# Merging the closing norm and store into the end of six local-attention layers, and scaling q and k on GpSimd

### Which function is being tuned?

```python
def ffn_layer(x, g, bln, W1, b1, W2, b2):
    mu = x.mean(-1, keepdims=True)
    var = ((x - mu) ** 2).mean(-1, keepdims=True)
    xn = (x - mu) / jnp.sqrt(var + 1e-05) * g + bln
    hg = xn @ W1 + b1
    a, gate = jnp.split(hg, 2, -1)
    return a * jax.nn.gelu(gate, approximate=False) @ W2 + b2
...
# attention: q = l2norm(q) * qs, k = l2norm(k) * ksc, rotary, window of 32 looking one window back
for i in range(DEPTH):          # 6
    x = attn_layer(shift_tokens(x), Wqkv[i], q_scale[i], k_scale[i], Wo[i]) + x
    x = ffn_layer(shift_tokens(x), ln_g[i], ln_b[i], W1[i], b1[i], W2[i], b2[i]) + x
...
x = _layernorm(x3 + local_layers(x3), axis=-1)
```

### What was edited?

GpSimd multiplies q and k together by their inverse norms; the exponential takes no scale, its bias is the negated maximum itself, and the small bias multiplication is gone. The store phase is gone. At the end of the local layers the last chunk's feed-forward is written anew: it uses several PSUM banks, shifts its tokens by copies on ScalarE and VectorE, centers with one matrix, and applies Gelu to each third as it comes. The closing norm's centering (of x3 and x, summed in PSUM), squares, variances, roots (logarithm and exponential), transposes and the output transfers are interleaved with it. Each layer loads one vector more.

```diff
+        CEN_B, VAR_B, DOWN0_B, GATE_B, VAL_B, DOWN_B = 7, 6, 2, (2, 3, 6), (7, 2, 3), 6
+        FC_B, FV_B, FT_B = (0, 1, 7, 3), (4, 5, 2, 6), (4, 5, 0, 1)
...
+                sp.dma_start(VEC[:, 2:3], ln_g[bass.ds(l, 1), :].rearrange("a p -> p a")).then_inc(d.ffn, 16)
...
-            shift(ALL_CHUNKS - 1, CHUNKS - 1)
+            for b in range(CHUNKS):
+                sp.wait_ge(e.fkept, b + 1)
+                sp.dma_start(out[0, CH * b:CH * (b + 1), :].rearrange("(t p) f -> p t f", p=P),
+                             y_tok[:, 4 * b:4 * b + 4, :]).then_inc(e.stored, 16)
+            sp.wait_ge(e.stored, 16 * CHUNKS)
...
-                tb = TB[:, par, GD:2 * GD].rearrange("p (h e) -> p h e", e=DH)
-                pool.tensor_tensor(tb, tb, A[:, g, GH:2 * GH].unsqueeze(2).to_broadcast([P, GH, DH]), ALU.mult).then_inc(s.scaled, 1)
-
-            def bias(G, par, g):
-                need(pool, s.maxed, G + 1)
-                need(pool, s.exped, G - 1)
-                pool.tensor_tensor(NB[:, par, :], NM[:, par, :], A[:, g, 0:GH], ALU.mult).then_inc(s.biased, 1)
+                tb = TB[:, par, :].rearrange("p (h e) -> p h e", e=DH)
+                pool.tensor_tensor(tb, tb, A[:, g, :].unsqueeze(2).to_broadcast([P, 2 * GH, DH]), ALU.mult).then_inc(s.scaled, 1)
...
-                if within(G + 2):
-                    bias(G + 2, g % 2, (g + 2) % 4)
...
-            for p in range(PIECES):
-                piece(p, LAST)
-                piece_left(p, LAST)
-            down(ALL_CHUNKS - 1)
+            def final_center(b):
+                pe.matmul(bank(FC_B[b]), c.center[:, :], x3[:, CH * b:CH * (b + 1)], start=True, stop=False)
+                if b == 2:
+                    pe.wait_ge(e.done0, 1)
+                if b == 3:
+                    pe.wait_ge(e.done, 1)
+                pe.matmul(bank(FC_B[b]), c.center[:, :], cols(c.xa, b), start=False, stop=True).then_inc(e.fc, 1)
+
+            def final_var(b):
+                pe.wait_ge(e.fsq, b + 1)
+                pe.matmul(bank(FV_B[b]), c.avg[:, :], FS[:, b, :], start=True, stop=True).then_inc(e.fv, 1)
+
+            def final_turn(b):
+                pe.wait_ge(e.fout, b + 1)
+                for i in range(4):
+                    m = pe.transpose(c.ps[:, FT_B[b], P * i:P * (i + 1)], FS[:, b, P * i:P * (i + 1)], c.ident[:, :])
+                m.then_inc(e.ft, 1)
+
+            pe.wait_ge(s.roped, ALL_GROUPS)
+            pe.wait_ge(s.ffn_done, END - 1)
+            final_center(0)
+            pe.wait_ge(e.shifted, 2)
+            pe.matmul(bank(CEN_B), c.center[:, :], XS2[:, :], start=True, stop=True).then_inc(e.cen, 1)
+            final_center(1)
+            pe.wait_ge(e.sq, 1)
+            pe.matmul(bank(VAR_B), c.avg[:, :], TR[:, 0, :], start=True, stop=True).then_inc(e.var, 1)
+            pe.wait_ge(s.gated, END * 3)
+            for j, (h0, w) in enumerate(HPART):
+                m = pe.matmul(bank(DOWN0_B), W2[0:w, j, :], H[0:w, j, :], start=(j == 0), stop=(j == 2))
+            m.then_inc(e.down0, 1)
+            final_var(0)
+            final_var(1)
+            pe.wait_ge(e.affined, 1)
+            for j, (h0, w) in enumerate(HPART):
+                if j == 0:
+                    pe.wait_ge(e.done0, 1)
+                if j == 2:
+                    pe.wait_ge(e.log, 1)
+                pe.matmul(bank(GATE_B[j])[0:w, :], W1[:, HID + h0:HID + h0 + w], XN[:, :], start=True, stop=True).then_inc(e.gate, 1)
+            for j, (h0, w) in enumerate(HPART):
+                if j > 0:
+                    pe.wait_ge(e.gelu, j)
+                pe.matmul(bank(VAL_B[j])[0:w, :], W1[:, h0:h0 + w], XN[:, :], start=True, stop=True).then_inc(e.val, 1)
+            pe.wait_ge(e.gelu, 3)
+            for j, (h0, w) in enumerate(HPART):
+                pe.wait_ge(e.h, j + 1)
+                m = pe.matmul(bank(DOWN_B), W2[0:w, j, :], H[0:w, j, :], start=(j == 0), stop=(j == 2))
+            m.then_inc(e.down, 1)
+            final_center(2)
+            final_var(2)
+            final_turn(0)
+            final_center(3)
+            final_turn(1)
+            final_var(3)
+            final_turn(2)
+            final_turn(3)
...
             def exps(G, par, g):
-                need(act, s.biased, G + 1)
+                need(act, s.maxed, G + 1)
                 need(act, s.p_turned, G - 1)
                 for h in range(GH):
                     m = act.activation(PR[:, par, h, :], s_bank[:, h % 2, (h // 2) * SPAN:(h // 2 + 1) * SPAN], ACT.Exp,
-                                       scale=A[:, g, h:h + 1], bias=NB[:, par, h:h + 1])
+                                       bias=NM[:, par, h:h + 1])
                 m.then_inc(s.exped, 1)
...
+            def final_square(b):
+                act.wait_ge(e.fc, b + 1)
+                act.activation(FS[:, b, :], bank(FC_B[b]), ACT.Square).then_inc(e.fsq, 1)
+
+            def final_root(b):
+                act.wait_ge(e.fv, b + 1)
+                act.activation(FR[:, b, :], bank(FV_B[b]), ACT.Ln, bias=c.eps5[:, 0:1]).then_inc(e.flog, 1)
+                act.wait_ge(e.flog, b + 1)
+                act.activation(FR[:, b, :], FR[:, b, :], ACT.Exp, scale=-0.5).then_inc(e.froot, 1)
+
+            act.wait_ge(s.resid, ALL_TILES)
+            act.wait_ge(s.ln_centered, END)
+            act.activation(XS2[0:64, :], c.xb[0:64, CH * (CHUNKS - 1) + 1:CH * CHUNKS + 1], ACT.Copy).then_inc(e.shifted, 1)
+            act.wait_ge(e.cen, 1)
+            act.activation(TR[:, 0, :], bank(CEN_B), ACT.Square).then_inc(e.sq, 1)
+            final_square(0)
+            act.wait_ge(e.var, 1)
+            act.activation(TR[:, 1, :], bank(VAR_B), ACT.Ln, bias=c.eps5[:, 0:1]).then_inc(e.log, 1)
+            act.wait_ge(e.log, 1)
+            act.activation(TR[:, 1, :], TR[:, 1, :], ACT.Exp, scale=-0.5).then_inc(e.root, 1)
+            final_square(1)
+            act.wait_ge(d.ffn, END_LOAD)
+            act.wait_ge(e.normed, 1)
+            act.activation(XN[:, :], XN[:, :], ACT.Identity, scale=VEC[:, 2:3], bias=VEC[:, 0:1]).then_inc(e.affined, 1)
+            for j, (h0, w) in enumerate(HPART):
+                act.wait_ge(e.gate, j + 1)
+                act.activation(GT[0:w, j, :], bank(GATE_B[j])[0:w, :], ACT.Gelu, bias=B1[0:w, 1, j:j + 1]).then_inc(e.gelu, 1)
+            act.preload_act_table_set("natural_log_exp_and_others")
+            final_root(0)
+            final_root(1)
+            final_square(2)
+            final_root(2)
+            final_square(3)
+            final_root(3)
...
-                need(dve, s.biased, G - 1)
+                need(dve, s.exped, G - 1)
...
+            def final_scale(b):
+                dve.wait_ge(e.froot, b + 1)
+                dve.wait_ge(e.fv, b + 1)
+                dve.tensor_tensor(FS[:, b, :], bank(FC_B[b]), FR[:, b, :], ALU.mult).then_inc(e.fout, 1)
+
+            def final_keep(b):
+                dve.wait_ge(e.ft, b + 1)
+                dve.tensor_copy(y_tok[:, 4 * b:4 * b + 4, :], bank(FT_B[b]).rearrange("p (t f) -> p t f", t=4)).then_inc(e.fkept, 1)
+
+            dve.wait_ge(s.resid, ALL_TILES)
+            dve.tensor_copy(XS2[64:P, :], c.xb[64:P, CH * (CHUNKS - 1):CH * CHUNKS]).then_inc(e.shifted, 1)
+            dve.wait_ge(e.down0, 1)
+            dve.wait_ge(staged[0], (END - 1) * 64 + 96)
+            dve.scalar_tensor_tensor(cols(c.xa, 2), bank(DOWN0_B), VEC[:, 1:2], cols(c.xb, 2), ALU.add, ALU.add).then_inc(e.done0, 1)
+            dve.wait_ge(e.root, 1)
+            dve.wait_ge(s.val, END * 3)
+            dve.tensor_tensor(XN[:, :], bank(CEN_B), TR[:, 1, :], ALU.mult).then_inc(e.normed, 1)
+            for j, (h0, w) in enumerate(HPART):
+                dve.wait_ge(e.gelu, j + 1)
+                dve.wait_ge(e.val, j + 1)
+                dve.scalar_tensor_tensor(H[0:w, j, :], bank(VAL_B[j])[0:w, :], B1[0:w, 0, j:j + 1], GT[0:w, j, :],
+                                         ALU.add, ALU.mult).then_inc(e.h, 1)
+            dve.wait_ge(e.down, 1)
+            dve.scalar_tensor_tensor(cols(c.xa, 3), bank(DOWN_B), VEC[:, 1:2], cols(c.xb, 3), ALU.add, ALU.add).then_inc(e.done, 1)
+            final_scale(0)
+            final_scale(1)
+            final_keep(0)
+            final_scale(2)
+            final_keep(1)
+            final_keep(2)
+            final_scale(3)
+            final_keep(3)
...
-        store_phase(nc, c, x3, out)
```

More of the change, by code:

```diff
@@ L1545 @@
                   "scaled rotated kprev turned qk_kept scored maxed exped p_turned pt_kept "
-                  "biased totaled recipd p_scaled attended ot_kept projected resid affined gelud gate "
+                  "totaled recipd p_scaled attended ot_kept projected resid affined gelud gate "
                   "val gated down ffn_done gate_kept ln_mean ln_centered ln_squared ln_var "
                   "ln_eps ln_log ln_rstd normed ln_diag ln_spread")
+END_COUNTERS = ("shifted cen sq var log root normed affined gate gelu val h down0 done0 down done "
```

(26 more changed lines are left out.)

### What does the profiler show before the change?

How to read it: one execution, slowest core, us unless ns; L and a number is a source line. 1 busy time by engine, 2 the same in 40 slices (tenths; PEclk the granted TensorE clock), 3 DMA queues, 4 the chain that set the end, 5 groups by cost and what they waited for, 6 DMA issues and landing times. The chain is left out here.

```text
span 2854.1 us, 72487 instructions
## 1 busy us (share of the span) xinstructions
PE 2587.1 (91%) x24589; PEld 1620.6 (57%) x24589; DVE 2173.1 (76%) x4500; ACT 2070.1 (73%) x4983; POOL 1513.2 (53%) x2353
## 2 busy tenths in 40 slices
PE   5889888866787799999999999999999999999994
PEld 2333333322232476777777777777777777777762
DVE  3778777547999687778778777888888778778764
ACT  1466666756663587888888888888888888888871
POOL 0000000006776676667666666776676667666650
PEclk7799999978889899999999999999999999999997
DMA  4000002004443221122212222222222221222110
GB/s 149 1 14 22 19 14 68 1 0 127 127 128 106 81 57 49 51 80 54 57 48 70 57 56 55 73 60 56 55 58 71 57 55 50 72 56 55 49 43 19
DMA packets 174574, 165.61 MB, mean 58 GB/s; under 512 B 41654, under 2 KB 148980, under 8 KB 174084
## 3 DMA queue, kind: packets, MB, share of 16 engines
q1 hardware_dynamic: 174212, 160.98, 20.2%
HBM read 63.02 MB, written 8.65 MB: 25 GB/s over the span
## 5 line engine op out<-in xcount | busy, mean ns | idle before, releaser
L1984 ACT ACTIVATE lo_PR<-ps,lo_NB,lo_A 128x96 f32<-128x96 f32 x1536 | 535.8, 434 | 7.2 <-POOL lo_NB L1762 1.8
L1751 POOL TENSOR_TENSOR lo_TB<-lo_TB,lo_RB 128x512 f32<-128x512 f32 x384 | 488.7, 1273 | 2.2 <-DVE lo_TB L2114 2.2
L616 DVE TENSOR_REDUCE ac_PM<-ps 128x1 f32<-128x512 f32 (+3 forms) x640 | 351.4, 604 | 128.1 <-PE ps L474 70.4
L1839 PE MATMUL ps<-lo_W,lo_XS 128*128 128x512 f32 x768 | 396.3, 598 | 18.2 <-DMA lo_W<-in_L_ffn_Wqkv 12.2
L597 ACT ACTIVATE ac_PT<-ps 128x1024 f32<-128x1024 f32 (+1 forms) x320 | 275.4, 896 | 147.0 <-PE ps L501 85.4
L1762 POOL TENSOR_TENSOR lo_NB<-lo_NM,lo_A 128x4 f32<-128x4 f32 x384 | 77.4, 202 | 518.7 <-DVE lo_NM L2126 518.7
L2120 DVE TENSOR_REDUCE lo_SS<-lo_SQ 128x8 f32<-128x512 f32 x384 | 262.4, 683 | 93.7 <-ACT lo_SQ L1997 92.9
L2002 ACT ACTIVATE lo_PTS<-ps 96x512 f32<-96x512 f32 x384 | 226.6, 590 | 140.4 <-PE ps L1852 137.4
L1766 POOL TENSOR_TENSOR lo_PR<-lo_PR,lo_RI 128x384 f32<-128x384 f32 x384 | 317.3, 826 | 2.1 <-DVE lo_RI L2091 2.1
L1845 PEld LDWEIGHTS ps<-ident,lo_TB 128*128 128x128 f32 x1536 | 192.8, 142 | 193.0 <-issue 171.2
L1884 PE MATMUL ps<-lo_W,lo_XS 128*128 128x256 f32 x768 | 269.0, 432 | 0.0
(11 more groups left out here) (244 smaller groups left out, 5643.7 us busy)
## 6 DMA issues: line engine op xcount, KB each, us to landing
lo_VB<-lo_VT SPq DMA_DIRECT2D x384, 96.0 KB, 2.2
sm_BS<-b_rows SPq DMA_DIRECT2D x128, 256.0 KB, 3.2
lo_VA<-lo_VT SPq DMA_DIRECT2D x384, 64.0 KB, 1.9
lo_VA<-lo_VT SPq DMA_DIRECT2D x384, 32.0 KB, 1.8
lo_XS<-xa SPq DMA_DIRECT2D x192, 32.0 KB, 1.9
lo_W<-in_L_ffn_Wqkv SPq DMA_DIRECT2D x24, 256.0 KB, 2.9
lo_XS<-xb SPq DMA_DIRECT2D x48, 128.0 KB, 2.3
ac_QS<-q_stack SPq DMA_DIRECT2D x16, 224.0 KB
```

Of the source, the lines that this page charges most:

```text
L616: dve.tensor_reduce(PM[:, st % 2, j, i, h:h + 1], bank("p1", k)[:, 0:w], AX.X, ALU.max, negate=True).then_inc(s.p1_maxed, 1)
L1751: pool.tensor_tensor(tb, tb, rb, ALU.add).then_inc(s.rotated, 1)
L1839: pe.matmul(c.ps[:, QK_B[par], :], XS[:, j % 2, :], W[:, g, 0:2 * GD], start=True, stop=True).then_inc(s.qk_done, 1)
L1984: m = act.activation(PR[:, par, h, :], s_bank[:, h % 2, (h // 2) * SPAN:(h // 2 + 1) * SPAN], ACT.Exp, scale=A[:, g, h:h + 1], bias=NB[:, ...
```

### How fast was the old version?

| | |
|---|---|
| median of 3 runs | 2862.91 us (2854.11 to 2863.82) |
| profiled execution, its time / its span | 2855.89 us / 2854.1 us |
| TensorE matmul busy | 2587.1 us, 91% of the span |
| VectorE / ScalarE / GpSimd busy | 2173.1 / 2070.1 / 1513.2 us |
| GpSimd weighting of the probabilities, 384 times | 826 ns each |
| GpSimd rotation sum of q and k, 384 times | 1273 ns each |

### What was expected?

TensorE was taken to bound the layers, busy 694 of 700 us, with the body about unchanged. The end's 41 us chain plus 5 us for the clock made 46 instead of 70, saving 24: 2838 us, range 2824 to 2852.

### Did it help?

Faster: a run takes 1.7% less time than it did.

| | before | after |
|---|---|---|
| median | 2862.67 us (2854.11 to 2863.82, 4 runs) | 2811.65 us (2808.67 to 2813.49, 4 runs) |
| profiled span | 2854.1 us | 2810.9 us |
| first to last attention residual | 1798.9 us | 1791.5 us |
| last residual to the end | 69.95 us | 33.6 us |

The ratio is 0.9833, with a 95% interval of 0.9817 to 0.985. The kernel became 51 us faster by the medians and 43 us by the spans of the two profiled executions.

The account below looks back on a forecast made before the run.

Parts of the forecast that it names:

- The body: Local layers: TensorE sets the pace, the weighting no longer waits for the row maximum, and time stays within 4 us.
- GpSimd keeps up: Local layers: scaling doubles from 613 ns to 1.22 us, the 202 ns bias goes, and idle time before it takes the addition.
- the feared delay of the transposes of q and k: Shortest steps: GpSimd falls behind, delaying them 0.1 us a group, 38 us in all, giving 2876 us; slower: 0.06.
- The forecast's load of 531 us in 700: Steady local layers: GpSimd, busy 481 of 700 us before, gains 0.41 us for each of 384 groups, reaching some 531.
- The new end: From the last attention residual to the end of the span: 46 us instead of 70, a saving of 24 us.
- residual to normed chunk: First part of the end's chain, from the last attention residual to the normed chunk: about 11 us.
- gates, values, down: Products of the last feed-forward, second part of the end's chain: 12 us.
- last closing norm, transposes, copy: Third part of the end's chain, after the last feed-forward: 13 us.
- last transfer: Final output transfer, closing the end's chain of 41 us: 5 us.
- stretch at the lower clock: In the end: 5 us added for about five matmul pairs at the lower level, 1.1 us each at full clock.
- three chunks of the closing norm overlapped with the feed-forward: In the end: the change overlaps three chunks of the norm with the last feed-forward; no separate size given.

### Why the prediction missed: the direction right, the size half

The main cause of the measured outcome is the new end. From the last attention residual to the end of the program 70 us became 33.6 us by the traces, and with the new end alone the kernel took 2822.8 us against 2863.4, 41 us of the 51. The change inside the layers alone took 2854.5 us, a gain of 9 us. Within the noise the two add up.

The forecast was a gain of 24 us: nothing in the layers, 46 us instead of 70 at the end. By the traces the layers gave 7.3 us more than forecast and the end 12.4 us more, and the part ahead of the layers, whose code did not change, was 0.5 us longer: 43 us. The other 8 of the 51 us are the difference between the traced executions and the medians.

**The body, "within 4 us of what it is": failed.** The forecast looked at GpSimd's load and at TensorE's pace and took the exponential for unchanged. Its instruction lost its scale operand and went from 434 to 353 ns, so that four in a row took 1.03 us instead of 1.40. In most steps that is hidden under TensorE, but once in each chunk ScalarE sets the pace: two table loads and the Gelu stand between the exponentials and the copy of the attention output that TensorE waits for. Before, 7.38 us passed from the start of those exponentials to that copy (1999.49 to 2006.87), after, 7.02 (1996.43 to 2003.45), and the tiles' attention residuals there came 21.98 us apart instead of 22.34; 0.36 us for each of 23 chunks is 8.3 us, and the layers became 7.3 us shorter. With a column of ones given back as scale, and nothing else changed, the exponentials took 440 ns, the residuals were 22.34 us apart again, and the layers took 10.4 us longer. The Trainium skill has this in "ScalarE: Activation LUTs", section "What ACT_TABLE_LOAD costs": each per-partition pointer operand of an ACTIVATE adds about 93 ns. The measured 81 ns a piece is near it, and so are the 0.37 us that four in a row became shorter.

**GpSimd keeps up: right.** The forecast had its scaling at 1.22 us and its idle time in front of the old bias as room for it. It took 1.04 us, GpSimd was busy 1328 us of the 1791 in the layers, and the feared delay of the transposes of q and k did not come: the residuals of the other tiles stayed 18.0 us apart. The forecast's load of 531 us in 700 has a slip that did not matter. It spread GpSimd's 1513 us over the 384 groups, but only 1235 us of them lie between the first and the last residual, 3.2 us a group and not 3.94, by which the load would have been 542 us; at the measured 1328 us in 1791 it is 519. The idle time was not simply filled: of 519 us in front of the old bias, 263 are now in front of the scaling and 130 in front of the weighting. That GpSimd no longer computes the bias brought no net gain either: with the scale operand given back to the exponential, the layers took 1801.9 us against 1798.9 before.

**The new end, "46 us instead of 70": failed in its sizes, by 12.4 us.** The plan of the end was right but for one point, and each term was too large:

| term | forecast | measured |
|---|---|---|
| residual to normed chunk | 11 us | 9.7 us |
| gates, values, down | 12 us | 8.8 us |
| last closing norm, transposes, copy | 13 us | 10.3 us |
| last transfer | 5 us | 4.8 us |
| stretch at the lower clock | 5 us | 0 |

The 12 us for gates, values and down had no parts to check; the 18 matmuls ran in a row in 8.0 us at the upper level, and VectorE's and ScalarE's work ran beside them. The one point: the forecast had three chunks of the closing norm overlapped with the feed-forward. In the trace two are (their squares, variances and roots); the third chunk's centering ends only at 2796.8, after the feed-forward's sum, and shares the last 10.3 us with the fourth.

**The clock, "5 us for a stretch at the lower level": failed, the largest single term.** In the new end the granted clock was 1.00 from the last residual until 2803. The matmuls of the closing norm, which fill the waits of the feed-forward, are what keeps it there: with them taken out and the old store phase put back behind the same feed-forward, it was 0.79 and 0.86 and the feed-forward 2.0 us longer. In the serial feed-forward of before the granted clock was 0.55 to 0.66 for 26 us, and its pairs took 2.05 us instead of 1.02, about 6 us in all; that is an estimate, from its variance, gain, gate and down products (1.84, 2.04, 6.13 and 4.35 us) set beside the same products of the kernel with added matmuls that comes next (0.95, 1.17, 3.06 and 2.74 us). With eleven pairs of idle-filling matmuls added to the kernel before, and nothing else, the gates took 1.02 us and the kernel 2855.9 us instead of 2864.1. The Trainium skill says in "TensorE: Matmul & The Clock Gate", Part 1, that the throttled state is the default and that activity releases it; that run agrees, with 0.87 and then 1.00 granted where it was 0.66 and 0.55.

**The base.** The sum started from a trace in which the end was short: 2855.89 us, where the median was 2862.7. Two other kernels with the very same serial feed-forward took 41.9 and 42.7 us for it, with a granted clock of 0.50 to 0.66 until its end, where that trace has 36.4 us and 1.00 for the last 10.5. A gain read off one trace of before was therefore some 7 us too small against the median. The other executions of the kernel before point the same way. In the 23 that ran beside the experiments, six had a mean granted clock of 0.953 to 0.956 and took 2850 to 2859 us, and seventeen had 0.947 to 0.952 and took 2861 to 2871 us; the traced one had 0.955. In the traces of all kernels the clock ahead of the end is the same, 0.89 up to the first residual and 1.00 in the layers. That the usual run of the kernel before has the longer low stretch at its end is therefore likely, but only one trace of it exists, so it is not shown.

Where the 36.4 us that the end gained by the traces went: 17.9 in the feed-forward (36.4 to 18.5), and 18.5 in the closing norm and store (33.55 to 15.05). Of the first, some 6 are the clock, by the estimate above; the rest is the shift by copies, the missing diagonal and the parallel pieces together, which no run separates. Of the second, 13.9 came in the kernel before from replacing square root and reciprocal (3.35 us for each chunk, one after the other on VectorE) by logarithm and exponential alone. With the store phase put back behind the new feed-forward the kernel took 2834.8 us, 23 more than the changed one.

### What carries over to other kernels?

Read what a change does to the operands of an instruction that stays: in the layers here, a scale vector removed from a short ScalarE operation was worth 10 us, and the work moved between engines cost 3. It counted in the one step of each chunk where ScalarE sets the pace. In a serial end, price every matmul at the clock that the rows show, and look whether work that has to be done anyway can fill its waits. Take the length of such an end from more than one execution. A long VectorE reciprocal of a whole tile is worth exchanging for logarithm and exponential where ScalarE is idle, before anything is overlapped.

### What did the runs show of the hardware?

- A 128x96 exponential from PSUM took 353 ns with a bias vector and 434 ns with a bias and a scale vector, 440 ns where the scale was a column of ones; four in a row took 1.03 and 1.40 us.
- A reciprocal of 128x512 on VectorE took 3.35 us; logarithm and exponential of a tile of that size on ScalarE 0.67 to 0.69 and 0.63 us.
- Useless matmuls in TensorE's waits made a kernel 8 us faster by the medians (2855.9 against 2864.1 us): pairs behind them took 1.02 us instead of 2.05.
- The same serial code, 36.4 us in one trace, took 41.9 and 42.7 us in two others, where the granted clock stayed at 0.50 to 0.66 until its end; the one trace was back at 1.00 for its last 10.5 us.
- A GpSimd multiplication with a broadcast operand took 613 ns for 256 columns and 1042 ns for 512, so it was not twice as long for twice the width.
